# First batch projected with whole fp32 weights, V bias carried to the output, last two pairs' probabilities turned by TensorE

### What is the reference?

```python
# B=8, S=256, D=128, 16 heads of 64, d_ff=512, all float32
xn = layernorm(x)
a  = layernorm(xn) * ln_w + ln_b
q, k, v = (einsum("bsd,hde->bshe", a, W) + b for W, b in ((W_q, b_q), (W_k, b_k), (W_v, b_v)))
pattern = softmax(causal(einsum("bqhe,bkhe->bhqk", q, k) / 8))
attn = einsum("bqhe,hed->bqd", einsum("bhqk,bkhe->bqhe", pattern, v), W_o) + b_o
h    = relu(einsum("bsd,fd->bsf", xn, ternary(W1)) + b1)   # ternary: clip(round(W / (mean|W| + eps)), -1, 1)
ffn  = einsum("bsf,df->bsd", h, ternary(W2)) + b2
return x + attn + ffn
```

### What does the change do?

For batch 0 alone, Q, K and V come from one fp32 product with the unsplit weights and the unsplit input, so ScalarE's copy of the first input, its transposes and the low part of the input go, and the split weights are first read in batch 1. V is evicted without its bias; the bias goes through W_o once and is added to the output bias. In batch 7 the last duo (pairs 6 and 7) is transposed by TensorE and copied out of PSUM by ScalarE and VectorE, pair 7 is divided by VectorE, and the last output step is split in two. The lists of the first, second and last batch are written anew.

```diff
-PE_HEAD = ("xa:0 xb:1 pr0:1 pr1:2 pr2:3 pr3:1 xn:0 s0 s1 pr4:3 v0:0 pr5:2 v1:1 ta:0 pr6:3 s2 s3 f0:3 s4 s5 pr7:1 "
+PE_HEAD = ("xb:0 pr0:1 pr1:2 pr2:3 pr3:1 xn:0 s0 s1 ta:2 bo:0 pr4:3 v0:0 pr5:2 v1:1 pr6:3 s2 s3 f0:3 s4 s5 pr7:1 "
...
-PE_TAIL = ("s1 z1-:3 pr4:1 s2 pr5:2 s3 pr6:0 s4 v0:3 pr7:1 s5 z2-:0 s6 z3-:2 s7 oa-:1 v1:0 f0:2 ob- v2:3 f1:1 "
-           "v3:0 z0:2 z1:3 z2:2 z3:1 oa:3 ob")
-ACT_HEAD = ("wh0 wh1 wh2 xa wh3 wh4 pr0 pr1 xn pr2 e0 e1 pr3 aa wh5 oh pr4 e2 e3 pr5 pr6 e4 e5 e6 e7 f0 e8")
+PE_TAIL = ("z1-:2 s1 pr4:3 v0:1 s2 pr5:3 v1:1 s3 pr6:0 pr7:2 s4 z2-:3 s5 z3-:2 oa-:0 s6 s7 f0:3 v2:2 f1:1 v3:3 "
+           "ob- z0:1 z1:2 tw6:0 tn3:3 tw7:1 z2:0 z3:2 oa:1 ob oc")
+ACT_HEAD = ("wh0 wh1 pr0 pr1 wh2 wh3 wh4 wh5 aa xn oh pr2 e0 e1 pr3 pr4 e2 e3 pr5 pr6 e4 e5 e6 e7 f0 e8 pr7 e9 "
...
-            "pr5 e8 pr6 e9 pr7 e10 e11 z2- e12 e13 e14 e15 z3- f0 z0 f1 z1 z2 z3")
-DVE_HEAD = ("lz nh wl0 wl1 wl2 xb wl3 xl m0 m1 xn m2 m3 v0 ln+ i0 th te0 te1 i1 m4 v1 m5 t0 i2 m6 m7 t1 t2 m8 m9 "
+ACT_TAIL = ("pr7- e9- e10- e11- xh f1- e12- e13- z0- pr0 pr1 e14- e15- xn pr2 pr3 e0 e1 pr4 e2 e3 z1- e4 e5 pr5 "
+            "e6 e7 pr6 pr7 e8 e9 z2- e10 z3- e11 f0 e12 f1 e13 e14 e15 z0 w6 z1 w7 z2 z3")
+DVE_HEAD = ("lz nh wl0 xb wl1 m0 m1 xn th m2 te0 bo te1 m3 v0 ln+ i0 i1 m4 v1 m5 t0 i2 m6 m7 t1 t2 m8 m9 m10 i3 "
...
-            "z2- i7 z3- t6 v0 t7 o- v1 v2 v3 z0 z1 z2 z3 o")
-POOL_HEAD = ("bo hs np vl0 g0 g1 vl1 ol p0 p1 p2 ln+ p3 xl+ p4 p5 p6 p7 h0 h1")
+DVE_TAIL = ("m1 m2 t7- m3 i0 v0 m4 m5 xn i1 z1- m6 m7 t0 i2 m8 t1 i3 m9 m10 t2 m11 i4 t3 v1 z2- i5 z3- m12 t4 t5 "
+            "m13 m14 m15 i6 v2 o- v3 i7 q7 z0 n3 z1 z2 z3 o")
+POOL_HEAD = ("hs np wl2 wl3 wl4 ol wl5 p0 p1 p2 ln+ p3 xl+ p4 p5 p6 p7 h0 h1 p0+ p1+ p2+ ln++ p3+ xl++ p4+ p5+ p6+ "
...
-            sp.dma_start(bv_all[:, :], b_v.broadcast_to([P, H * E])).then_inc(bias_in, 16)
...
-                nc.vector.tensor_tensor(v[:, t, HALF[half]], bank("v", n, b), bv_all[:, HALF[half]], ALU.add).then_inc(v_done, 1)
+                nc.vector.tensor_copy(v[:, t, HALF[half]], bank("v", n, b)).then_inc(v_done, 1)
...
+                    if b == 0:
+                        wait_weights_of_pair(n, pair)
+                        last = nc.tensor.matmul(dst, raw[kind][:, cols], x2T[:, :], start=True, stop=True)
+                        continue
...
+            def turn_wide(pair):
+                wait_divided(pair)
+                dst = halves("tw", pair, B - 1)
+                for h in range(2):
+                    nc.tensor.transpose(dst[:, h, 0:P], ordered(pair, h)[:, 0:P], ident[:, :])
+                    last = nc.tensor.transpose(dst[:, h, P:S], ordered(pair, h)[:, P:S], ident[:, :])
+                last.then_inc(last_wide_psd, 1)
...
+            def turn_narrow():
...
+                for n in range(2 * 2):
+                    last = nc.tensor.transpose(bank("tn", DUOS - 1, B - 1)[:, n * P:n * P + P],
+                                               ordered(PAIRS - 2 + n // 2, n % 2)[:, S:W], ident[:, :])
+                last.then_inc(last_narrow_psd, 1)
```

More of the change, by code:

```diff
@@ L24 @@
          ("v", HALF[0]), ("q", HALF[1]), ("k", HALF[1]), ("v", HALF[1])]
+SPLITS = [(name, half) for half in range(2) for name in "qk"] + [("v", 0), ("v", 1)]
 NBUF = 8
@@ L76, in steps @@
         name, _, bank = word.partition(":")
-        off = {"-": -1, "+": 1}.get(name[-1], 0)
+        off = name.count("+") - name.count("-")
         name = name.rstrip("+-")
@@ L85, in whole @@
     out = steps(head, 0)
-    for batch in range(1, B - 1):
+    for batch in range(2, B - 1):
         out += steps(plan, batch)
@@ L202, in attention_ffn_kernel @@
         abs_total = sem("abs_total")
+        out_bias_psd = sem("out_bias_in_psum")
+        last_wide_psd = sem("last_wide_in_psum")
+        last_narrow_psd = sem("last_narrow_in_psum")
         pr_psd, v_psd, s_psd, z_psd, f_psd = (sem(f"{n}_in_psum") for n in ("pr", "v", "s", "z", "f"))
         o_psd, xh_psd, xn_psd = (sem(f"{n}_in_psum") for n in ("o", "xh", "xn"))
-        w_hi_done = sem("w_hi_done")
+        w_hi_done = [sem(f"w_hi_done{n}") for n in range(len(SPLITS))]
         wo_hi_done = sem("wo_hi_done")
@@ L239, in attention_ffn_kernel @@
         masks = sem("masks")
-        wv_lo_done = sem("wv_lo_done")
-        late_hi = sem("late_hi")
-        late_lo = sem("late_lo")
+        w_lo_done = [sem(f"w_lo_done{n}") for n in range(len(SPLITS))]
         wo_lo_done = sem("wo_lo_done")
-        out_bias_ready = sem("out_bias_ready")
         spread_done = sem("spread_done")
@@ L252, in attention_ffn_kernel, with wait_weights, low_part @@
         h_ready = sem("h_ready")
+        def wait_weights(eng, n):
+            name, half = SPLITS[n]
+            for at, (part, cols) in enumerate(PARTS):
+                if part == name and cols.start // (H * E // 2) == half:
+                    eng.wait_ge(w_in[at], 16)
+        def low_part(op, eng, n):
+            name, half = SPLITS[n]
+            eng.wait_ge(w_hi_done[n], 1)
+            op(wlo[name][:, HALF[half]], raw[name][:, HALF[half]], whi[name][:, HALF[half]].bitcast(F32), ALU.subtract)\
+                .then_inc(w_lo_done[n], 1)
         def wait(eng, s, value):
@@ L263, in halves, with on_tensor_engine, prob_parts, ordered @@
             return bank(kind, index, b).rearrange("p (a s) -> p a s", a=2)
+        def on_tensor_engine(b, pair):
+            return b == B - 1 and pair >= PAIRS - 2
+        def prob_parts(b, pair, h):
+            p = prob[:, pair % NBUF, h, :, :, :]
+            if on_tensor_engine(b, pair):
+                p = p.rearrange("p j g k -> p (j g k)")
+                return (p[:, 0:P].rearrange("p (k j) -> p j k", j=QT), p[:, P:W].rearrange("p (g k j) -> p g j k", g=TILES, j=QT))
+            return p[:, :, 0, :], p[:, :, 1:3, :].rearrange("p j g k -> p g j k")
+        def ordered(pair, h):
+            return prob[:, pair % NBUF, h, :, :, :].rearrange("p j g k -> p (j g k)")
+        def divide_by_sums(op, b, pair):
+            j = pair % NBUF
+            for h in range(2):
+                if on_tensor_engine(b, pair):
+                    first, later = ordered(pair, h)[:, 0:P], ordered(pair, h)[:, P:W]
+                else:
+                    first, later = prob[:, j, h, :, 0, :], prob[:, j, h, :, 1:3, :]
+                op(first, first, inv_sum[:, j, 2 + h:3 + h], 0.0, ALU.mult, ALU.add)
+                last = op(later, later, inv_sum[:, j, h:h + 1], 0.0, ALU.mult, ALU.add)
+            return last
+        pT_last = pT[:, DUOS - 1, :, :, :, :, :].rearrange("p i g n h q -> p (i g n h q)").rearrange("p (n h w) -> p n h w", n=2, h=2)
         block = ctx.enter_context(nc.Block())
@@ L394, in divide @@
                 wait(pool, inv_ready, PAIRS * b + pair + 1)
[L395 to L401, removed]
+                divide_by_sums(nc.gpsimd.tensor_scalar, b, pair).then_inc(prob_ready, 1)
             def hidden(b, n):
@@ L463, in exponentials, with copy_wide @@
                 j = pair % NBUF
[L464 to L465 removed]
+                first, later = prob_parts(b, pair, h)
+                nc.scalar.activation(later, s_ps[:, pair % 2, h, 0:S].rearrange("p (g j k) -> p g j k", g=TILES, j=QT), ACT.Exp,
                                      bias=neg_max[:, j, h:h + 1], scale=-1.0, accum_out=row_sum[:, j, h:h + 1])
[L467 to L468 removed]
+                nc.scalar.activation(first, s_ps[:, pair % 2, h, S:W].rearrange("p (j k) -> p j k", j=QT), ACT.Exp,
+                                     bias=neg_max[:, j, 2 + h:3 + h], scale=-1.0,
                                      accum_out=row_sum[:, j, 2 + h:3 + h]).then_inc(exp_done, 1)
+            def copy_wide(pair):
+                act.wait_ge(last_wide_psd, pair - PAIRS + 3)
+                nc.scalar.activation(pT_last[:, pair % 2, :, 0:S], halves("tw", pair, B - 1), ACT.Copy).then_inc(last_wide, 1)
             def copy_heads(b, duo):
@@ L680, in _ @@
                     first_heads_norm()
-                elif kind == "xl":
-                    first_low_input()
                 elif kind == "wl":
-                    low_part(index)
+                    low_part(nc.vector.tensor_tensor, dve, index)
+                elif kind == "bo":
+                    output_bias()
+                elif kind == "q":
+                    wait(dve, inv_ready, PAIRS * b + index + 1)
+                    divide_by_sums(nc.vector.tensor_scalar, b, index).then_inc(last_prob_ready, 1)
+                elif kind == "n":
+                    dve.wait_ge(last_narrow_psd, 1)
+                    nc.vector.tensor_copy(pT_last[:, :, :, S:W], bank("tn", index, b).rearrange("p (n h q) -> p n h q", n=2, h=2))\
+                        .then_inc(last_narrow, 1)
                 elif kind == "th":
@@ L711, in wait_taken @@
                     wait(pe, z_lo, PAIRS // 2 * b + index + 1)
+                elif kind == "tw":
+                    pe.wait_ge(last_wide, index - PAIRS + 3)
+                elif kind == "tn":
```

(81 more changed lines are left out.)

103 lines of the change are left out of this document (40 added, 63 removed), and 3 rows, old and new, of the table DVE_HEAD.

### What does the profiler show before the change?

One profiled execution on the slowest core, in us unless ns is written; L12 is line 12 of the kernel. 1 busy time (PEld: TensorE's weight loads), 2 busy tenths in 40 slices (PEclk: granted clock), 3 DMA queues, 4 the chain that ended last, 5 costly groups with the idle time before them and its releaser, 6 DMA issues.

```text
span 238.3 us, 7681 instructions
## 1 busy us (share of the span) xinstructions
PE 218.0 (91%) x2645; PEld 186.6 (78%) x2645; DVE 206.7 (87%) x838; ACT 195.1 (82%) x732; POOL 187.2 (79%) x371
## 2 busy tenths in 40 slices
PE   5986379999989999999999998999999999888975
PEld 5866268898878898888889887888888787667755
DVE  3378979999998999999999999899999899999731
ACT  4588578998999799988999799979998799997240
POOL 6928796899788988899689978898789868988430
PEclk9997769999999999999999999999999999999999
DMA  6990055574566366565567365646766546768820
GB/s 165 296 290 4 1 133 115 117 169 86 136 129 142 92 154 160 133 136 133 127 136 174 73 140 131 147 103 135 176 115 156 128 98 130 178 123 200 194 87 22
DMA packets 24742, 31.96 MB, mean 134 GB/s; under 512 B 2688, under 2 KB 23680, under 8 KB 24704
## 3 DMA queue, kind: packets, MB, share of 16 engines
q1 hardware_dynamic: 24560, 31.47, 56.8%
q10 hardware_dynamic: 144, 0.01, 0.0%
HBM read 5.26 MB, written 1.05 MB: 26 GB/s over the span
## 4 chain that ended last, share of the span: by engine, by line
PE 41%; DVE 19%; POOL 16%; DMA 11%; SPq 5%; ACT 4%; issue 3%; POOLq 0%; DVEq 0%
DMA pT<-blocks 10%; PE s_ps L771 8%; DVE blocks L593 6%; PE m_ps L798 6%; DVE s_ps L580 5%; SPq L298 5%; PE m_ps L745 5%; POOL prob L399 5%; POOL prob L397 4%; PE m_ps L747 3%; PE m_ps L746 3%; PE m_ps L802 2%; POOL xh_cur L361 2%; POOL xn_cur L342 2%; ACT prob L464 2%
## 5 line engine op out<-in xcount | busy, mean ns | idle before, releaser
L464 ACT ACTIVATE prob<-s_ps,neg_max 128x256 f32<-128x256 f32 x128 | 66.3, 518 | 17.3 <-DVE neg_max L580 17.0
L399 POOL TENSOR_SCALAR prob<-prob,inv_sum 128x256 f32<-128x256 f32 x128 | 62.7, 489 | 0.0
L593 DVE STREAM_TRANSPOSE blocks<-prob 128x768 f32<-128x768 f32 x64 | 60.5, 961 | 0.9
L397 POOL TENSOR_SCALAR prob<-prob,inv_sum 128x128 f32<-128x128 f32 x128 | 48.4, 378 | 15.5 <-DVE inv_sum L587 15.3
L580 DVE CUSTOM_DVE_ANT_0 s_ps<-s_ps,causal 128x256 f32<-128x256 f32 x128 | 54.5, 426 | 0.0
L771 PE MATMUL s_ps<-qk 64*64 64x128 f32 (+2 forms) x1280 | 48.3, 287 | 5.8 <-ACT prob L467 5.8
L467 ACT ACTIVATE prob<-s_ps,neg_max 128x128 f32<-128x128 f32 x128 | 52.7, 412 | 0.0
L771 PEld LDWEIGHTS s_ps<-qk 64*64 64x64 f32 x1280 | 41.1, 138 | 12.9 <-issue 10.1
L798 PE MATMUL m_ps<-pT,v 128*64 128x256 f32 x256 | 40.0, 389 | 4.6 <-DMA pT<-blocks 3.8
L580 DVE CUSTOM_DVE_ANT_0 s_ps<-s_ps,causal_first 128x128 f32<-128x128 f32 x128 | 42.4, 331 | 0.0
L580 DVE DVE_READ_ACCUMULATOR2_ANT neg_max<- 128x1 f32 x256 | 36.2, 141 | 0.0
(11 more groups left out here) (110 smaller groups left out, 535.7 us busy)
## 6 DMA issues: line engine op xcount, KB each, us to landing
pT<-blocks SPq DMA_DIRECT2D x128, 192.0 KB, 3.7
xT_cur<-in_xT SPq DMA_DIRECT2D x8, 128.0 KB, 2.4
outT<-out_sb SPq DMA_DIRECT2D x8, 128.0 KB, 1.7
x_all<-in_x SPq DMA_DIRECT2D x1, 768.0 KB, 9.3
wv_raw<-in_w_v SPq DMA_DIRECT2D x2, 256.0 KB, 5.2
bv_all<-in_b_v SPq DMA_DIRECT2D x1, 512.0 KB, 6.1
wo<-in_w_o SPq DMA_DIRECT2D x1, 512.0 KB, 7.3
x_all<-in_x SPq DMA_DIRECT2D x2, 128.0 KB, 3.2
```

Source lines behind the costliest of these rows:

```text
L397: nc.gpsimd.tensor_scalar(prob[:, j, h, :, 0, :], prob[:, j, h, :, 0, :], inv_sum[:, j, 2 + h:3 + h], 0.0, ALU.mult, ALU.add)
L399: last = nc.gpsimd.tensor_scalar(prob[:, j, h, :, 1:3, :], prob[:, j, h, :, 1:3, :], inv_sum[:, j, h:h + 1], 0.0, ALU.mult, ALU.add)
L464: nc.scalar.activation(prob[:, j, h, :, 1:3, :].rearrange("p j g k -> p g j k"), s_ps[:, pair % 2, h, 0:S].rearrange("p (g j k) -> p g j k ...
L593: nc.vector.transpose(blocks[:, duo, :, n, :, :], prob[:, pair % NBUF, :, :, :, :] .rearrange("p h j g k -> p (j g) h k")).then_inc(turned, 1)
```

### How fast was the old version?

| what | value |
|---|---|
| median of the runs | 238.01 us |
| the profiled execution's own time; its span | 240.06 us; 238.3 us |
| busy over the span | PE 218.0 us (91%), DVE 206.7 (87%), ACT 195.1 (82%), POOL 187.2 (79%) |
| stretch 0 to 20 us, busy | PE 14.6, DVE 9.5, ACT 12.7, POOL 12.9 |
| stretch 20 to 40 us, busy; granted clock | PE 14.7, DVE 17.5, ACT 14.4, POOL 16.5; 0.69 and 0.79 in its two halves |
| stretch 57 to 84 us, busy; granted clock | PE 26.0, DVE 25.0, ACT 24.2, POOL 22.5; 1.00 |
| stretch 220 to 238.3 us, busy | PE 14.2, DVE 8.0, ACT 3.9, POOL 5.0 |
| one block transpose of a pair (DVE L593) | 961 ns, 64 of them |
| one V eviction with bias (DVE L607) | 681 ns, 32 of them |
| one division of a head (POOL L397 + L399) | 378 + 489 ns |

### What was predicted before the run?

Where the change acts, head and tail were taken as bound by chains, not by an engine's total. 238.0 - 5 (tail) - 2.3 (head), steady batches nothing, gave 230.7 us, between 227.3 and 234.3.

### Did it help?

The kernel now needs 1.7% more time.

The changed kernel takes 243.17 us (median of 11 runs, lowest 241.53). Its ratio to the kernel before is 1.0173, 95% interval 1.0124 to 1.0222, about 4.1 us slower at 239 us. The ratio rests on fast runs alone, and three slow ones, at 246, 420 and 716 us, are left out of it. The profiled execution took 241.85 us (span 240.1 us), 1.3 us under that median; that of the kernel before took 240.06 us, 0.7 us over the median of all its runs (239.4 us), so the two spans (238.3 and 240.1 us) lie closer together than the times.

What follows compares the result with a forecast made beforehand.

Steps and rivals of the forecast that it cites:

- 2.3 us from the head: Start of the kernel, where VectorE and ScalarE wait on each other: earlier first projection and shadowed ternary weights gain 2.3 us.
- 5 from the tail: End of the kernel: transposes on TensorE remove 7.4 us of DMA issue and landing; gain 4.5 to 6 us, 5 taken.
- the batches between keep their time: Steady batches: order kept, a copy of V from PSUM should cost what the addition cost; nothing counted.
- let the first projection start about 1 us earlier: Head: with whole weights the low part of the input goes, so the first projection starts about 1 us earlier.
- The fifth exponential comes at about 23 instead of 25.4.: Head, ScalarE: ternary weights, which held VectorE 6 us and idled ScalarE 2.2, no longer delay it; about 23 instead of 25.4 us.
- made in the shadow of the late first exponentials: Head, VectorE: ternary weights are made while ScalarE's first exponential slips from 14.1 to about 17 us.
- Whole fp32 products: Head, TensorE: two passes of fp32 cost more, twice as much at the low clock.
- the terms of the forecast: Tail: divided probabilities at about 224 us, transposes and copies about 1.7, last `z` near 225.7, about 5 us behind it.
- The strongest way to slower: Late first exponential not won back, TensorE idles, 4 to 5 us lost at low clock; tail gains only 2: 240.5 us.
- within 2%: Whole kernel: time within 2% of the kernel before, chance 0.13; faster by over 2% 0.84, slower 0.03.

### Why was the prediction wrong?

The forecast was 230.7 us, 7.3 us faster: 2.3 us from the head, 5 from the tail. The kernel is about 4 us slower instead. With the new head and the old tail it cost 6.2 us, so the head missed by about 8.5 us and the tail by about 3. That the batches between keep their time came true: five of them take 129.2 us instead of 130.0, and a V copy takes 679 ns where the addition took 681.

**The main cause.** The change carries the V bias through W_o with 8 fp32 matmuls of one column each, 16 passes in the trace, placed in the head of the program between the first scores and the fifth projection. With these alone left out (the output then lacks the V bias's share), the kernel takes 1.0019 times the kernel before (0.9966 to 1.0072) instead of 1.0173 (1.0124 to 1.0222): 3.7 of the roughly 6 us that the new head costs. The product itself takes 2.36 us, and the fifth projection starts at 19.14 us where the eviction that it also needs would have let it start near 18.1; the first V then waits 0.7 us for the bias's PSUM bank, whose eviction stands behind the first of the two ternary weights on VectorE. The rest of the stretch goes with the clock. With the bias product in place TensorE's granted clock was 0.54 of full speed from 18 to 22 us and 0.61 from 22 to 26, and a projection of one pair took 2.0 us; without it the clock was 1.00 in both stretches, and the projection took 1.1. From the fifth projection to the third scores TensorE needed 8.0 us with it and 4.5 without. Of the eight kernels run besides, all three that have the product at that place (in one the products behind it were split again, in one the input came first, in one the tail was the old one) show 0.50 to 0.67 between 18 and 22 us, and all five that leave it out or have it later show 1.00 there. It holds beyond the profiled executions: the granted clock over the whole kernel, as a mean over its runs under 250 us, is 0.965 to 0.970 in the four kernels with the product at that place and 0.974 to 0.979 in the five others.

Two things limit this. The clock also falls where no such product stands: the kernel before has 0.81 and 0.77 in the same stretches, and the kernel without the product has 1.00 there but then 0.59 from 26 to 30 us and 0.50 from 30 to 40, where the changed kernel has 1.00 and 0.66. So in the two traces only 1.1 us of the gain are left at batch 2's statistics (52.85 instead of 53.94 us); the 3.7 us are the figure of the times. And with the product and its eviction moved behind the hidden layer's first half, and nothing else changed, the ratio was 1.0067 (1.0020 to 1.0115), so 2.5 of the 3.7 us belong to the place of the product and its eviction.

The page *TensorE: Matmul & The Clock Gate* of the Trainium skill, section "What's actually happening", says that "the default state is throttled, and activity releases the throttle". The trace agrees on the level: from 20 to 24 us the granted clock is 0.50, the lower of the two levels (1.2 GHz). Busy time in the sense of the profile's row doesn't explain the difference: with the product TensorE was busy for 1.43 us of those from 16 to 18 and 2.00 of those from 18 to 20, and the clock fell to 0.58; without it for 0.39 and 1.61, and the clock stayed at 1.00.

**The second cause.** The forecast let the first projection start about 1 us earlier, since the first input's low part falls away. It started 0.34 us later, at 8.26 instead of 7.92 us. VectorE's new list has the low part of W_q ahead of the scaling of the first input. That low part needs a high part from ScalarE, which now waits for both halves of W_q, until 5.09 us, and then loads its function table for 1.28 us; before, the same load stood at 1.18 us, under the wait for the first weights. With the scaling moved ahead of the low part, alone, the first projection started at 7.10 us, the first scores at 11.99 instead of 13.70, and the ratio fell from 1.0173 to 1.0082 (1.0034 to 1.0129), 2.2 us; the two intervals just touch, and the traces show 1.9 us at batch 2's statistics. The step that failed was to count the work taken off a chain and not what the new order put in front of it.

The two together, 3.7 and 2.2 us, are 5.9 us, and the new head with the old tail cost 6.2 us (ratio 1.0259, 1.0172 to 1.0346). They need not add up in full: with both undone, and ScalarE's third eviction early, the ratio was 0.9968 (0.9928 to 1.0007), 4.9 us below the changed kernel. The fifth exponential came at 24.87 us then (before 25.36).

**"The fifth exponential comes at about 23 instead of 25.4."** It came at 28.83 us. That the ternary weights (the FFN's rounded weights, made by VectorE) would be made in the shadow of the late first exponentials was only partly so: the first exponential came at 17.97 us, a microsecond later than the 17 that was forecast, and the ternary weights ended at about 23.1 us instead of 24.5. But they no longer bounded the head by themselves: the chain runs through the first of them, on VectorE from 17.84 us, to the bias's eviction at 21.66, and from there over TensorE's first V, at 21.92, and on TensorE up to the third scores. The forecast gave the bias product no term at all, neither its 2.4 us, nor its bank, nor what it would do to the clock. That missing term is the failed step.

**Whole fp32 products.** They were feared in the forecast, and they do take longer, 2.0 us for a pair at the low clock. In the second half of batch 0 they are not the cause: with pairs 4 to 7 and all of V computed from split parts again the ratio was 1.0167 (1.0100 to 1.0234), since the first V still waited for the bias's bank until 21.93 us. And the kernel with the two causes undone has whole products and a head level with the old one (batch 2's statistics at 49.03 us, before 49.41). The first four pairs stayed whole in every run; there the forecast was right that they cost more, 5.13 us instead of 3.93, and how much of these 1.2 us reaches the end is not shown.

**ScalarE's weight parts ahead of the third eviction.** I took this for a rival once the result was known. With that eviction early the fifth projection began at 15.47 us instead of 18.39, and the time did not move (1.0033 against 1.0019, both without the bias product): VectorE's ternary weights were next.

**"The tail gives 4.5 to 6 us; I take 5."** The mechanism held, the size did not: the regrouping of the last probabilities by DMA left the chain, and from the output of batch 5 to the last output the tail took 41.9 us instead of 43.8, a gain of 1.9. Batch 5's output was 3.66 us late after the change; taking that off, the divided probabilities stood at 225.75 us (229.41 - 3.66), not at 224, against data landed at 229.92 before: 4.2 us gained. Then 7.8 us passed from the first transpose to the last output step, where 5.5 had passed from the first `z` product: 2.3 us lost. Against the terms of the forecast: the divided probabilities came 1.8 us later than it had them; from them to the last `z` (probabilities times V, at 231.99 us) it was 2.6 us instead of the 1.7 for transposes and copies; behind it 5.4 us instead of 5. That is 3 us together. The largest, the late probabilities, has two parts. The last exponentials end 4.0 us later than before (226.59 - 3.66 against 218.94), because the new lists put both evictions of the hidden layer, which had stood behind them (at 220.98 and 226.49 us, the second in the wait for the DMAs), ahead of the last ones, and the output products of the batch before ahead of the last scores; and the division took 2.6 us and not 1.2. Its second head took 1.21 and 0.63 us on the chain where the first took 0.49 and 0.26, while GpSimd subtracted the hidden layer's low part from 227.32 to 228.70 us. The section "SBUF: two separate sides" of *SBUF — State Buffer* in the Trainium skill calls the port pair that the two engines share an exclusive lock, held for a whole instruction. The trace agrees: VectorE's 1.28 us instruction ends 0.08 us after GpSimd's. No run separates this wait from the rest of the tail.

**The strongest way to slower** was named as 4 to 5 us lost in the head at the low clock, with a gain of only 2 us in the tail, at 240.5 us. The traces show nearly these sizes, 4.5 us lost by batch 2's statistics and 1.9 gained in the tail. Its trigger was taken to be the late first exponential, though, and not the one-column matmuls. Both 240.5 us and the measured ratio of 1.0173 fall under "within 2%", which was given 0.13.

What stays open: how the 3.7 us divide between the bias product's own time, its bank and the clock, other than by the trace (8.0 against 4.5 us, of which 0.7 is the bank); what makes the clock fall in one stretch and not in another; and whether the run with all causes undone is truly faster than the kernel before, as its interval ends at 1.0007.

### What carries over to other kernels?

A small product that "costs nothing" by its operands can be dear on an in-order engine: price it by its instruction count (8 one-column fp32 matmuls, 16 passes, took 1.8 to 3.1 us here), by the bank that it holds until another engine's list comes to it, and by the clock that its place goes with. When work is taken off a start-up chain, write down for each engine what the new list puts ahead of the first instruction on that chain, and under which wait. When a wait at the end is removed, ask what had been filling it: that work has to go somewhere, and here it went ahead of the last exponentials.

### What did the runs show of the hardware that had not been expected?

- Eight fp32 matmuls of one column with a new 128x128 weight each stand in the trace as 16 passes with 16 weight loads. They took 1.84 to 3.07 us in the six kernels that have them, 0.12 to 0.19 us for each pass, and 2.36 us in the changed kernel.
- TensorE's granted clock was 0.54 between 18 and 22 us with them at 16.93 us, although the page counts the engine busy, and 1.00 without. Where they stood at 24.65 us, the clock was 1.00 for the next 2 us.
- A function table load of ScalarE (1.28 us) stood behind the wait for the first weights, at 5.09 us, when its first instruction waited for two transfers, and at 1.18 us when it waited for one.
